# A graph attention layer on one core: 18 of 48 adjacency tiles scanned in the edge stage instead of the projecting stage

## What was changed

The first stage still projects all 48 tiles, but scans only tiles 0 to 29 (`EARLY = 30`). Its search, crowd and key steps are laid out over the 48 rounds by estimated cost. Tiles 30 to 47 are loaded (into two buffers), searched, checked and ranked in the first 19 units of the edge stage, and after unit 19 a second, smaller plan is made for them; unit 24 is the first that needs it. To make room in the on-chip memory, the gathered rows lie in a ring of 20 blocks instead of 3 buffers of 10, the weighted rows in a ring of 16 instead of 2 of 10, and some arrays of the edge stage share their place (`owner` with `distance`, `result` with `below` and `grown`, `kept` with `x_part`). Six tiles of `x` are held instead of four, and the statistics run one tile further ahead.

```diff
-XB = 4
-AB = 3
+XB = 6
+EARLY = 30
...
+def buffer_of(t):
+
+    return t % 3 if t < EARLY else (t - EARLY) % 2
...
+def scan_step(nc, dve, sb, t, n, first):
+
+    search(nc, dve, sb, t, n)
+    if t > first:
+        steps, wait = steps_of(t - 1), len(placed(t)) // 2
+        for m in range(steps * max(0, n - wait) // wait, steps * max(0, n + 1 - wait) // wait):
+            rank(nc, dve, sb, t - 1, m)
...
+def spread_over(costs, rounds):
+
+    whole, done, rounds_of = sum(costs), 0.0, []
+    for c in costs:
+        rounds_of.append(min(rounds - 1, int((done + c / 2) / whole * rounds)))
+        done += c
+    return rounds_of
+
+
+def search_cost(t, n):
+    a, b = placed(t)[n]
+    return 0.3 + 0.00107 * (b + SENTINELS - a)
...
 def project_and_scan(nc, sb, x, adj, table):
...
+    dve_items = [("key", g, 1.15) for g in range(GROUPS)] + [("crowd", k, 4.1) for k in range(len(shares))]
+    dve_items += [("scan", (t, n), search_cost(t, n)) for t in range(1, EARLY) for n in range(len(placed(t)))]
+    dve_round = spread_over([c for _, _, c in dve_items], TILES)
...
+            for t in range(TILES):
+                moments(t + 3)
+                scale(t + 2)
+                for (kind, what, _), r in zip(dve_items, dve_round):
+                    if r != t:
+                        continue
+                    if kind == "key":
+                        key(what)
+                    elif kind == "crowd":
+                        crowded(what)
+                    else:
+                        scan_step(nc, dve, sb, *what, 1)
...
-                check(t, 0)
+                due = [item for item, r in zip(act_items, act_round) if r == t]
+                for item in due[:1]:
+                    check_rows(nc, act, sb, *item)
                 if t >= 1:
                     h_out(t - 1)
-                deviation(t + 2)
-                check(t, 1)
+                deviation(t + 3)
+                for item in due[1:]:
+                    check_rows(nc, act, sb, *item)
...
+    AHEAD, TURNS, RING, PRODUCTS = 3, 4, 20, 16
+    late = next(u for u, w in enumerate(UNITS) if w.tile >= EARLY)
+    PLANNED = late - 5
+    dve_items = [(t, n) for t in range(EARLY, TILES) for n in range(len(placed(t)))]
+    dve_round = spread_over([search_cost(*item) for item in dve_items], PLANNED)
...
-        nodes = buf("nodes", [P, AHEAD, BLOCKS, TABLE])
-        weighted_h = buf("weighted_h", [P, 2, BLOCKS, HF])
+        nodes = buf("nodes", [P, RING, TABLE])
+        weighted_h = buf("weighted_h", [P, PRODUCTS, HF])
...
             for u, w in enumerate(UNITS):
-                k = u % AHEAD
-                if u >= AHEAD:
-                    pool.wait_ge(weighted, 2 * (u - AHEAD) + 2)
+                k, old = u % AHEAD, max(node_old[u], u - AHEAD)
+                if old >= 0:
+                    pool.wait_ge(weighted, 2 * old + 2)
+                if u == late:
+                    pool.wait_ge(late_planned, 1)
...
+                for t in range(EARLY, TILES):
+                    if scanned_in[t] == u - 1:
+                        candidates(nc, pool, sb, t)
...
+                for t in range(EARLY + 2, TILES):
+                    if scanned_in[t - 2] == u:
+                        load_adj(sp, sb, adj, t)
...
+                facts_out(u + 3)
                 square(u + 4)
-                facts_out(u + 3)
+                for item in due[:1]:
+                    check_rows(nc, act, sb, *item)
                 if u >= 1 and UNITS[u - 1].last:
                     grow(UNITS[u - 1].group)
+                for item in due[1:]:
+                    check_rows(nc, act, sb, *item)
...
+                for (t, n), r in zip(dve_items, dve_round):
+                    if r == u:
+                        scan_step(nc, dve, sb, t, n, EARLY)
+                if u == PLANNED:
+                    for n in range(steps_of(TILES - 1)):
+                        rank(nc, dve, sb, TILES - 1, n)
+                    plan_late()
```

More of the change, by code:

```diff
@@ L147, with runs @@
 RESTS = max(u.rests for u in UNITS)
+def runs(v0, end, what):
+    while v0 < end:
+        v1 = v0
+        while v1 < end and what(VISITS[v1]) == what(VISITS[v0]):
+            v1 += 1
+        yield v0, v1
+        v0 = v1
 def broadcast_rows(ap, rows=P):
@@ L174, in width_of, with occupant, adj_landed, fresh_layout @@
     return N + SENTINELS * len(LAYOUTS[layout_of(t)]) if t else N
+def buffer_of(t):
+    return t % 3 if t < EARLY else (t - EARLY) % 2
+def occupant(t):
+    return max((s for s in range(t) if buffer_of(s) == buffer_of(t)), default=None)
+def adj_landed(t):
+    return 16 * sum(len(LAYOUTS[layout_of(s)]) if s else 1 for s in range(t + 1) if buffer_of(s) == buffer_of(t))
+def fresh_layout(t):
+    return t >= 1 and (not occupant(t) or layout_of(occupant(t)) != layout_of(t))
+def sentinel_writes(t):
+    return sum(fresh_layout(s) for s in range(1, t + 1))
@@ L177, in load_adj, with steps_of, cut_count @@
+def steps_of(t):
+    return sum(2 * (v.slots // 8) - 1 for v in VISITS if v.tile == t)
+def cut_count(t):
+    return sum(steps_of(s) for s in range(1, t))
 def load_adj(sp, sb, adj, t):
-    u = t % AB
+    u, old = buffer_of(t), occupant(t)
+    if old is not None:
+        sp.wait_ge(sb["searched"], old + 1)
+        sp.wait_ge(sb["checked"], 2 * old + 2)
     if t == 0:
-        sp.dma_start(sb["adj_rows"][:, u, 0:N], adj[0:P]).then_inc(sb["adj_loaded"][u], 16)
+        sp.dma_start(sb["adj_rows"][u][:, 0:N], adj[0:P]).then_inc(sb["adj_loaded"][u], 16)
@@ L181, in load_adj @@
         return
     for (lo, hi), (a, b) in zip(LAYOUTS[layout_of(t)], placed(t)):
[L183 to L192, removed]
+        sp.dma_start(sb["adj_rows"][u][:, a:b], adj[t * P:(t + 1) * P, lo:hi]).then_inc(sb["adj_loaded"][u], 16)
@@ new lines, in search @@
+def search(nc, dve, sb, t, n):
+    a, b = placed(t)[n]
+    if n == 0:
+        dve.wait_ge(sb["adj_loaded"][buffer_of(t)], adj_landed(t))
+        dve.wait_ge(sb["sentinels_set"], sentinel_writes(t))
+        if t >= 3:
+            dve.wait_ge(sb["cands_ready"], t - 2)
+    ins = nc.vector.max_index(sb["places"][:, t % 2, 8 * n:8 * n + 8], sb["ones"][:, 0:8],
+                              sb["adj_rows"][buffer_of(t)][:, a:b + SENTINELS])
+    if n == len(placed(t)) - 1:
+        ins.then_inc(sb["searched"], 1)
@@ new lines, in rank @@
+def rank(nc, dve, sb, t, n):
+    cut = cut_count(t)
+    for v in (v for v in VISITS if v.tile == t):
+        steps = 2 * (v.slots // 8) - 1
+        if n >= steps:
+            n, cut = n - steps, cut + steps
+            continue
+        first = 8 * next(s for s, seg in enumerate(LAYOUTS[layout_of(t)]) if seg[0] == v.lo)
+        part = sb["cands"][:, t % 2, first:first + 8 * len(v.segments)]
+        best = sb["info" + v.kind][:, v.place, 8 * (n // 2):8 * (n // 2) + 8]
+        if n:
+            dve.wait_ge(sb["cut_step"], cut + n)
+        else:
+            dve.wait_ge(sb["cands_ready"], t)
+        if n % 2 == 0:
+            nc.vector.max(best, part).then_inc(sb["cut_step"], 1)
+        else:
+            nc.vector.match_replace(part, best, part, 0.0).then_inc(sb["cut_step"], 1)
+        return
@@ new lines, in scan_step, with check_rows @@
+def scan_step(nc, dve, sb, t, n, first):
[4 more added lines that the diff above has]
+            rank(nc, dve, sb, t - 1, m)
+def check_rows(nc, act, sb, t, half):
+    u, w = buffer_of(t), width_of(t)
+    if half == 0:
+        act.wait_ge(sb["adj_loaded"][u], adj_landed(t))
+        act.wait_ge(sb["sentinels_set"], sentinel_writes(t))
+    if 2 * t + half:
+        act.wait_ge(sb["checked"], 2 * t + half)
+    cols = slice(0, w // 2) if half == 0 else slice(w // 2, w)
+    nc.scalar.activation(sb["positive"][:, 0:cols.stop - cols.start], sb["adj_rows"][u][:, cols], ACT.Relu,
+                         accum_out=sb["sums"][:, t, half:half + 1]).then_inc(sb["checked"], 1)
@@ new lines, in candidates @@
+def candidates(nc, pool, sb, t):
+    u, k, tested = t % 2, layout_of(t), sb["tested"]
+    w = 8 * len(LAYOUTS[k])
+    places, place, inside, falling = (sb[n][:, u, 0:w] for n in ("places", "place", "inside", "falling"))
+    pool.wait_ge(sb["searched"], t + 1)
+    if t >= 3:
+        pool.wait_ge(sb["cut_step"], cut_count(t - 1))
+    nc.gpsimd.tensor_copy(place, places).then_inc(tested, 1)
+    pool.wait_ge(tested, 4 * t - 3)
+    nc.gpsimd.tensor_tensor(inside, sb["lens"][k][:], place, ALU.subtract).then_inc(tested, 1)
+    nc.gpsimd.tensor_tensor(falling, sb["bases"][k][:], place, ALU.subtract).then_inc(tested, 1)
+    pool.wait_ge(tested, 4 * t - 1)
+    nc.gpsimd.tensor_scalar(inside, inside, 0.0, None, ALU.is_gt).then_inc(tested, 1)
+    pool.wait_ge(tested, 4 * t)
+    nc.gpsimd.tensor_tensor(sb["cands"][:, u, 0:w], inside, falling, ALU.mult).then_inc(sb["cands_ready"], 1)
@@ L211, in _ @@
                              W[:, kc * P:(kc + 1) * P, :].rearrange("h p f -> p h f")).then_inc(w_loaded, 16)
-            for u in range(1, XB):
```

(187 more changed lines are left out.)

261 lines of the change are left out of this document (131 added, 130 removed).

## The program it belongs to

```python
h = jnp.maximum(_layernorm(x, axis=-1), 0.0)
h = jnp.einsum('ni,hif->hnf', h, W)
s1 = jnp.einsum('hnf,hf->hn', h, a1)
s2 = jnp.einsum('hnf,hf->hn', h, a2)
scores = leaky_relu(s1[:, :, None] + s2[:, None, :], 0.2)
scores = jnp.where(adj[None] > 0, scores, -9e15)
att = jax.nn.softmax(scores, axis=-1)
out = jnp.einsum('hnm,hmf->hnf', att, h)        # then heads side by side
return x + jax.nn.elu(out)
```

## Baseline

| | |
|---|---|
| median of 3 runs | 880.54 us (879.61 to 882.35) |
| the profiled execution | 881.74 us, span 880.2 us, granted TensorE clock 0.872 |
| busy, share of the span | TensorE 70%, VectorE 88%, ScalarE 53%, GpSimd 51% |
| projecting stage ends, plan begins | about 490 us |

### Its profile

One profiled execution on the slowest core, in us unless ns is written; L12 is line 12 of the kernel. 1 busy time (PEld: TensorE's weight loads), 2 busy tenths in 40 slices (PEclk: granted clock), 3 DMA queues, 4 the chain that ended last, 5 costly groups with the idle time before them and its releaser, 6 DMA issues. The chain is left out here.

```text
span 880.2 us, 9193 instructions
## 1 busy us (share of the span) xinstructions
PE 612.1 (70%) x2178; PEld 357.5 (41%) x2178; DVE 774.3 (88%) x1715; ACT 465.9 (53%) x695; POOL 449.7 (51%) x1004
## 2 busy tenths in 40 slices
PE   0035566676666676757676339979998998998883
PEld 0013333343333343434343136545554554554442
DVE  4699999999998998999899747768997999999995
ACT  0126788898888887888789131112332233323231
POOL 3403444443434343343433257777777777777620
PEclk9977888889898888898988658999998998998987
DMA  9643999999999999999996047778888889998852
GB/s 295 265 143 108 379 405 406 414 417 414 418 413 418 415 417 413 416 415 416 408 413 269 24 140 206 213 234 247 250 275 275 270 284 296 296 305 293 282 185 96
DMA packets 86011, 269.53 MB, mean 306 GB/s; under 512 B 16129, under 2 KB 24321, under 8 KB 81218
## 3 DMA queue, kind: packets, MB, share of 16 engines
q1 hardware_dynamic: 66194, 203.13, 59.4%
q0 software_dynamic: 19760, 65.78, 24.5%
HBM read 243.49 MB, written 25.37 MB: 305 GB/s over the span
## 5 line engine op out<-in xcount | busy, mean ns | idle before, releaser
L330 DVE FIND_INDEX8 places<-ones,sb_adj_rows 128x8 uint32<-128x392 int32 (+6 forms) x240 | 337.2, 1413 | 0.0
L433 ACT ACTIVATE positive<-sb_adj_rows 128x3088 bf16<-128x3088 int32 (+3 forms) x96 | 266.2, 2773 | 0.0
L494 PE MATMUL psH<-sb_W,normedT 128*128 128x512 f32 x384 | 247.7, 738 | 1.7 <-ACT normedT L454 1.7
L1066 PE MATMUL psO<-weighted_h,ident 128*128 128x512 f32 x276 | 163.7, 684 | 19.6 <-issue 19.3
L486 PE MATMUL psT<-ident,normed 128*128 128x128 f32 x192 | 38.0, 330 | 199.6 <-ACT normed L447 199.6
L837 POOL DMA_INDIRECT nodes<-table,column x138 | 139.2, 1009 | 46.9 <-issue 39.5
L536 POOL TENSOR_TENSOR node_sum<-node_sum,h_rows 128x512 f32<-128x512 f32 x48 | 61.1, 1272 | 153.4 <-ACT h_rows L463 153.4
L991 DVE TENSOR_TENSOR weighted_h<-nodes,psW 128x2048 f32<-128x2048 f32 (+4 forms) x66 | 138.7, 2142 | 0.0
L495 PEld LDWEIGHTS psS<-sb_Wa,normedT 128*128 128x128 f32 x384 | 84.9, 221 | 116.1 <-issue 116.1
L842 POOL DMA_INDIRECT nodes<-table,list_column x109 | 112.2, 1029 | 37.2 <-issue 31.7
L1072 PE MATMUL psO<-weighted_h,to_row 128*128 128x512 f32 x218 | 125.7, 665 | 1.7 <-DVE weighted_h L991 1.7
(11 more groups left out here) (155 smaller groups left out, 834.2 us busy)
## 6 DMA issues: line engine op xcount, KB each, us to landing
sb_adj_rows<-in_adj_dram SPq DMA_DIRECT2D x36, 1344.0 KB, 13.4
sb_adj_rows<-in_adj_dram SPq DMA_DIRECT2D x36, 960.0 KB, 9.5
sb_adj_rows<-in_adj_dram SPq DMA_DIRECT2D x36, 576.0 KB, 6.9
table<-h_rows SPq DMA_DIRECT2D x48, 260.0 KB, 9.6
sb_x_rows<-in_x_dram SPq DMA_DIRECT2D x48, 256.0 KB, 9.8
x_part<-in_x_dram SPq DMA_DIRECT2D x19, 512.0 KB, 5.6
out_dram<-result SPq DMA_DIRECT2D x19, 512.0 KB, 4.7
sb_adj_rows<-in_adj_dram SPq DMA_DIRECT2D x10, 720.0 KB, 9.4
```

The costliest lines, as they stand in the source:

```text
L330: ins = nc.vector.max_index(places[:, t % 2, 8 * s:8 * s + 8], sb["ones"][:, 0:8], adj_rows[:, u, a:b + SENTINELS])
L433: ins = nc.scalar.activation(positive[:, cols], adj_rows[:, u, cols], ACT.Relu, accum_out=sb["sums"][:, t, half:half + 1])
L494: nc.tensor.matmul(psH[:, t % 2], normedT[:, t % 2, kc], sb["W"][:, kc], start=(kc == 0), stop=(kc == KC - 1))
L1066: nc.tensor.matmul(psO[:, o, to], sb["ident"][:], weighted_h[:, u % 2, q], start=a, stop=False)
```

## Expected

The prediction took VectorE to bound the kernel, its work moved and not removed, so the sum was one of idle time: 880 - 140 (projecting stage) + 133 (edge stage), about 873 us, range 845 to 905.

## Timing with the edit

New time over old: 1.0098, so slower.

The kernel became slower: 890.39 us, median of 10 runs (887.44 to 892.6), beside 882.04 us before (878.55 to 883.77). The ratio is 1.0098, with a 95% interval of 1.0081 to 1.0115. The profiled execution took 886.97 us, its span is 885.4 us. That is shorter than all ten runs of the median, so the two profiles, spans of 880.2 and 885.4 us, show 5.2 of the 8.35 us that lie between the medians; where the other 3 us lie is not shown.

A forecast was written before the change was run, and what follows sets the result against it.

The forecast's parts named there:

- VectorE bounds the kernel, and its work stays: Whole kernel: VectorE is busy for 774.3 of 880.2 us, and the change moves nearly all of that work rather than removing it.
- The projecting stage ends near 350 us, 140 us earlier: Projecting stage: with 18 tiles' scans moved out, it ends near 350 us instead of near 490 us.
- pace of 6.6 us a tile: Projecting stage: four engines stand close together near 6 us and in lockstep take 6.6 us a tile, from 35 us on.
- 6.0 was put: Projecting stage: TensorE needs 255.9 us over 43 tiles, 6.0 us a tile.
- 5.7 was put: Projecting stage: the transfers of the DMA engines fall to about 5.7 us a tile.
- The edge stage receives 144 us and 6 us for a second plan: Edge stage: 18 moved tiles at about 8 us bring 144 us, and a second plan some 6 us.
- Longer rounds give gathers time, so some 18 us of VectorE's idle time in the edge stage fills; net plus 133 us: Edge stage: longer rounds shorten VectorE's waits, mostly 28.0 us for gathered rows, by some 18 us; net plus 133 us.
- The waits for gathers stay: Edge stage, slower case: 3 MB adjacency tiles beside gathers and fewer node buffers keep the waits; with slower projection, about 900 us.
- The other half of that way: Projecting stage, slower case: projection reaches only 6.9 us a tile, part of the way to about 900 us.

## Looking back

### Why the prediction was wrong

The forecast was 873 us, faster; measured was 890.39, slower by 1.0%. The time lies in the forecast's range of 845 to 905 us, but on the other side of the kernel before.

**Main cause.** The time went up because VectorE, which does 774 us of work in either kernel, got more idle time in the edge stage: 66.8 us there instead of 56.1. The buffers for gathered rows became a ring of 20 blocks, and in that ring two units of ten blocks overlap the unit just before them. Their gathers start only when that unit has been weighed, 9.85 and 9.60 us after GpSimd was ready, and VectorE then stands idle for 6.3 + 5.4 us at the one and 12.4 us at the other. With nothing changed but the places of two units in the ring, so that this overlap is gone, the kernel took 866.35 us, 24 us less, and was faster than the kernel before by 1.7%.

**"VectorE bounds the kernel, and its work stays": right.** It was busy for 773.6 us beside 774.3. With the places mended and the first loads for the edge stage issued behind the last store of the projecting stage, the kernel took 861.3 us, with VectorE busy for 90% of the span.

**"The projecting stage ends near 350 us, 140 us earlier": right.** The plan began at 351.5 us instead of 491.0. The pace of 6.6 us a tile was right as a whole and less so in its terms: between 45 and 340 us (46.3 tiles by the count of matmuls) TensorE was busy for 5.2 us a tile where 6.0 was put, and the DMA engines, 0.96 busy, for about 6.1 where 5.7 was put without a row.

**"The edge stage receives 144 us and 6 us for a second plan": too large.** It received 134.0 us, plan included. The end of the projecting stage was forecast from a pace and not from this term, so nothing made up for it there; it made the forecast for the edge stage 16 us too slow.

**"Longer rounds give gathers time, so some 18 us of VectorE's idle time in the edge stage fills; net plus 133 us": the step that failed.** (144 + 6 - 18 is 132; the 1 us changes nothing.) The idle time did not fall by 18 us but rose by 10.7, a miss of 28.7 us. By luck the 16 us of work that were put too high hid more than half of it, and the net was plus 144.7 us. The rounds without an overlap did fill: from 500 to 600 us VectorE is busy 98.1 of 100 us. But the wait for gathered rows in all stayed, 29.5 us beside 28.0, and 6.3 us for candidates and 3.1 us inside the second plan came on top. The step took a longer round as more time for a gather, and did not ask when each gather may start. That could be read in the kernel after: the ring of 20, the rule that sends a unit to 0 where it doesn't fit, and the units' sizes (four of 8, then 7, 7, 10, 9, ...) tell which unit shares a place with its neighbour.

**"The waits for gathers stay" as the way to the other side: the right place, half of the mechanism.** For a time of about 900 us the prediction gave two reasons why the waits would stay, a 3 MB load of `adj` beside the gathers of a round and fewer buffers for them. Both are at work, and the runs tell them apart. The loads double the landing of a gather (4.1 us at the median before the change, 8.4 us after, for edges taken directly), and with the late loads left out (16 tiles scanned on stale data) the kernel took 876.6 us, 14 less and 0.6% under the kernel before. So a late start at the short landing would not have made the kernel slower; it took the loads as well. With the places mended and the loads left out it took 861.95 us, some 4 less than with the places alone (7.4 in the edge stage of the profiled executions). So the place of two units is the larger cause; the loads lengthen what it exposes, and 4 to 7 us of their 14 are their own. That the ring has 20 blocks instead of 30 did not have to cost this: with the two places changed it has 20 as well. The other half of that way, a pace of 6.9 us a tile in projection, did not come.

**Not in the sum at all: the seam of the two stages.** VectorE's wait before the plan grew from 2.7 to 8.6 us, since the last store of the table stands in the queue behind 3 MB loads for the next stage. With the loads of tiles 30 and 31 issued behind the store, the wait was 3.6 us and the time 886.37 us, 4 less, at the edge of what the intervals tell apart. What the stage won in idle time elsewhere paid for it, so the stage's end still fell where it was forecast.

### What to carry to other kernels

When work moves between stages on the engine that bounds both, the move by itself wins nothing; write the sum as idle time, keep the work that leaves and the work that arrives at one figure, and name for each wait that should shrink what lets it start, not only how long it may last. When a buffer becomes a ring of uneven pieces, list for each piece which older piece it overlaps: one that meets its direct neighbour cannot be fetched ahead, and here other places for two pieces cost nothing. Put loads for a later stage behind the stores that the end of the present stage awaits. Mind what issuing them takes there: SyncE needed 4.2 us for the eight parts of the two loads, and the plan began 0.6 us after the last of them. Issuing them behind the wait for the store was not tried.

### What the runs showed of the hardware

Gathers beside large loads land late: a median of 8.4 us (edges taken directly) and 6.7 us (edges from the list) between 375 and 700 us, and 3.8 and 4.0 us where the loads were left out, though the DMA engines moved 300 GB/s there against over 400 in most of the projecting stage. The Trainium skill, "DMA: Bandwidth & Descriptors", section "Queues, rings and completion order", says that each DMA engine takes turns between the queues that have work for it, a packet at a time; the trace agrees in so far as a gather that shares the engines with a load takes about twice as long, and no run here shows the single turns.

A store waits behind loads of its own queue: it landed 9.6 us after its issue with 3 MB loads ahead of it, and 2.1 us after its issue with the loads right behind it. The same section says that on each DMA engine the descriptors of a ring are consumed in order. The trace agrees: with the loads issued behind the store, the wait of VectorE that hung on it fell from 8.6 to 3.6 us.

TensorE's granted clock was lower where the same work was spread over a longer time: 0.78 in the plan and edge stages, 534 us long (between its two levels of 1.2 and 2.4 GHz), beside 0.87 before, 389 us long, while in the first stage, which became shorter, it rose from 0.87 to 0.93. For nearly the same matmuls TensorE was busy for 371.5 us in the second stage beside 325.8. It cost nothing that the runs show: with the places and the order of the late loads mended, the clock was still 0.85 over the span beside 0.872 before, and the kernel took 861.3 us.
